# A load of 17 registers per turn split into a load of 16 and a load of one

## The edit

In the turns that need a node block, the load of 17 consecutive words becomes a load of 16 words followed by a load of one word into `node_reg`. The same words reach the same registers. The load after the last turn reads the same word as before, through the new helper argument.

```diff
             def load_blocks(k, c, node):
-                regs = blk_regs + [node_reg] if node else blk_regs
-                dve.load(regs, tbrow[32 * k:32 * k + 1, bass.ds(c * ENTRY, len(regs))])
-
-            def load_node(k):
-                dve.load([node_reg], tbrow[32 * k:32 * k + 1, TURNS * ENTRY + BODY:(TURNS + 1) * ENTRY])
+                dve.load(blk_regs, tbrow[32 * k:32 * k + 1, bass.ds(c * ENTRY, BODY)])
+                if node:
+                    load_node(k, c)
+
+            def load_node(k, c):
+                dve.load([node_reg], tbrow[32 * k:32 * k + 1, bass.ds(c * ENTRY + BODY, 1)])
...
-                load_node(HALF[L])
+                load_node(HALF[L], TURNS)
...
-                load_node(0)
+                load_node(0, TURNS)
```

## The computation

```python
x = _layernorm(x + relu(segment_sum(all_msg[rel_type, src] * norm * gate, dst)))      # L0
x = _layernorm(x + segment_sum((x @ W.T + b)[src], dst))                              # L1
x = _layernorm(x + layer2(x, edge_attr, src, dst))     # L2: two products per edge, gate, sum, norm
for W, b, g, beta in ((W0, b0, g0, beta0), (W1, b1, g1, beta1)):                      # L3, L4
    h = (x3 + segment_sum(x3[dst], src) / deg) @ W.T + b
    x3 = silu(norm(h) * g + beta)
```

## The kernel as it stood

| what | value |
|---|---|
| median of 3 runs | 7908.59 us |
| profiled execution, its own time | 7922.67 us |
| its span in the trace | 7920.9 us |
| busy: PE, POOL (GpSimd), DVE, ACT | 67%, 63%, 53%, 28% |
| chain that ended last: PE, issue, POOL, DVEq, DMA, DVE | 31%, 17%, 14%, 13%, 11%, 11% |
| of that chain, line 757 on DVEq (the load) | 10% |
| loads of line 757 | 260, median 3.826 us, shortest 1.105 us, longest 4.275 us |

### Its profile

One profiled execution on the slowest core, in us unless ns is written; L12 is line 12 of the kernel. 1 busy time (PEld: TensorE's weight loads), 2 busy tenths in 40 slices (PEclk: granted clock), 3 DMA queues, 4 the chain that ended last, 5 costly groups with the idle time before them and its releaser, 6 DMA issues.

```text
span 7920.9 us, 128626 instructions
## 1 busy us (share of the span) xinstructions
PE 5270.3 (67%) x22602; PEld 3729.4 (47%) x22602; DVE 4214.5 (53%) x11705; ACT 2184.2 (28%) x4501; POOL 5008.0 (63%) x5181
## 2 busy tenths in 40 slices
PE   6999356565000566667999999999766666566565
PEld 3444233333000334335888888888534343333343
DVE  7700366565000455555666666666555555566665
ACT  3445011111000000002655555555311111133332
POOL 0477677776777777775444444444577777677775
PEclk9999677777555787888999999999877777676776
DMA  6454344444000344445554545555433334433434
GB/s 175 140 155 151 77 110 109 110 110 95 4 3 3 103 116 115 116 117 116 138 131 127 128 125 130 130 129 130 104 108 107 109 108 107 95 111 111 113 110 92
DMA packets 806730, 865.05 MB, mean 109 GB/s; under 512 B 582365, under 2 KB 627251, under 8 KB 794021
## 3 DMA queue, kind: packets, MB, share of 16 engines
q0 software_dynamic: 251904, 656.71, 31.8%
q1 hardware_dynamic: 498374, 60.19, 5.3%
q10 hardware_dynamic: 56412, 147.72, 5.0%
HBM read 713.27 MB, written 148.72 MB: 109 GB/s over the span
## 4 chain that ended last, share of the span: by engine, by line
PE 31%; issue 17%; POOL 14%; DVEq 13%; DMA 11%; DVE 11%; SPq 2%; ACT 1%; POOLq 0%; ACTq 0%
PE ps L1369 17%; POOL r_src L428 11%; DVEq L757 10%; PE ps L1451 4%; DVE acc L790 3%; PE ps L1462 3%; DMA arena<-t_rel,rec 2%; DMA arena<-t_h,rec 2%; POOL arena L452 2%; DMA arena<-t_x,rec 2%; DMA rec<-r_dst 2%; DVE onehot L783 2%; DMA arena<-t_y,rec 2%; PE ps L1387 2%; DVE acc L1010 1%
## 5 line engine op out<-in xcount | busy, mean ns | idle before, releaser
L1369 PE MATMUL ps<-arena,onehot 128*128 128x256 f32 (+1 forms) x4992 | 1886.4, 508 | 1866.9 <-DVE onehot L783 865.7
L1369 PEld LDWEIGHTS ps<-arena,onehot 128*128 128x128 f32 x4992 | 1094.9, 245 | 2579.0 <-issue 1795.3
L790 DVE TENSOR_TENSOR acc<-acc,ps 128x256 f32 (+1 forms) x3328 | 1396.8, 420 | 1035.7 <-PE ps L1369 977.5
L452 POOL DMA_INDIRECT arena<-t_pg,rec x832 | 803.1, 965 | 1080.4 <-DMA rec<-r_dst 489.1
L783 DVE TENSOR_SCALAR onehot<-lane,rec 128x128 f32<-128x128 f32 x2496 | 719.6, 301 | 1187.0 <-DMA rec<-r_src 612.0
L428 POOL DMA_INDIRECT r_src<-scat x800 | 949.9, 1187 | 515.6 <-issue 509.5
L452 POOL DMA_INDIRECT arena<-t_y,rec x832 | 792.9, 953 | 351.1 <-issue 179.9
L452 POOL DMA_INDIRECT arena<-t_rel,rec x832 | 791.8, 952 | 320.8 <-issue 189.6
L452 POOL DMA_INDIRECT arena<-t_x,rec x832 | 792.4, 952 | 294.5 <-issue 168.1
L452 POOL DMA_INDIRECT arena<-t_h,rec x832 | 792.1, 952 | 289.5 <-issue 202.8
L1369 PE MATMUL ps<-arena,early 128*128 128x256 f32 x1664 | 622.7, 505 | 512.9 <-DVE early L780 259.6
(11 more groups left out here) (185 smaller groups left out, 8673.1 us busy)
## 6 DMA issues: line engine op xcount, KB each, us to landing
t_rel<-arena ACTq DMA_DIRECT2D x98, 1024.0 KB, 4.1
rec<-r_dst SPq DMA_DIRECT2D x1664, 3.0 KB
early<-in_edge_attr SPq DMA_DIRECT2D x832, 32.0 KB
arena<-t_rel,rec POOLq DMA_INDIRECT x832
arena<-t_h,rec POOLq DMA_INDIRECT x832
arena<-t_pg,rec POOLq DMA_INDIRECT x832
arena<-t_x,rec POOLq DMA_INDIRECT x832
arena<-t_y,rec POOLq DMA_INDIRECT x832
```

Of the source, the lines that this page charges most:

```text
L452: pool.indirect_dma_start(out=G[:, s, 0:width], out_offset=None, in_=table, in_offset=bass.IndirectOffsetOnAxis(ap=r[:, column:column + 1] ...
L790: V.tensor_tensor(a, a, bank[:, 0:width], ALU.add).then_inc(done[L], 1)
L1369: T_.matmul(ps[j % 4][:, 0:width], rows_of, G[:, j % U, 0:width], start=True, stop=True).then_inc(summed[L], 1)
```

## On the chip

The edit cost 0.52% of the run time.

The changed kernel takes 7951.42 us (median of 5 runs, 7948.52 to 7957.5) where the kernel before, in 5 runs, takes 7911.84 (7903.19 to 7914.43). The ratio is 1.0052, with a 95% interval of 1.0038 to 1.0067: slower by about 40 us (30 to 53 by the interval). The profiled execution has a span of 7955.7 us against 7920.9, 34.8 us more.

What follows compares the result with a forecast made beforehand. GpSimd's 16 gathers, 20.0 us, were taken to pace a turn in layers 0, 1, 3 and 4. About 0.22 us in each of 235 turns is 51 us; about 60% passing, 30 us, gives 7938 us, range 7912 to 7968.

Steps and rivals of the forecast that it cites:

- What bounds a turn: Layers 0, 1, 3 and 4: GpSimd's 16 gathers take 20.0 us; the rest is mostly gathers waiting for DVE's adds.
- No gain from the short load: Load at each turn's head: 16 words keep the same start, so the split saves nothing from the slow case, 3.63 us.
- guess of 0.1 us for address and issue: Second load instruction in each split turn: another 0.1 us, within about 0.22 us added per turn.
- How much passes: In 235 turns of five layers, about 60% of 51 us added was to reach the end, 30 us.
- The threshold: Turns with the short load, one in four: no stall to lengthen; in turns that already stall, extra time passes nearly whole.
- The way to the other side: Gathers swallow nearly all added time, about 7912 us; chance 0.29 for within 0.2%, 0.05 for faster by over 0.2%.
- the ring of gathers: The 8 buffers between GpSimd's gathers and DVE, whose slack could absorb added time; waits for DVE sum to 113 us of 1000.

## Afterwards

### Why the prediction was nearly right, and what its size missed

The measured outcome, 40 us slower, has one main cause: the split lengthens the stretch at the head of each turn in which DVE does nothing, by about 0.2 us, and in three turns of four that runs on, nearly whole, into gathers that wait for DVE to free a buffer. In the layers that GpSimd paces, what the gathers of 46 turns each waited beyond the usual 0.30 us grew from 151 to 184 us, in as many waits (158) as before. With the same loads, but the single word moved to the end of the turn before in these layers, the cost was gone (1.0002).

- **What bounds a turn.** The prediction said that GpSimd's 16 gathers, 20.0 us, pace a turn in layers 0, 1, 3 and 4, and that the rest is waits for DVE's adds. That held: GpSimd's idle time before the gathers of these layers grew by 35.4 us, the span by 34.8, as close as that partly by chance.
- **No gain from the short load.** It said that a load's cost follows its start and that 16 words from the same start stay slow. Right: 17 words took 3.83 us, 16 take 3.62, and the single word 0.31 with 0.13 for address and gaps, so 4.06. Its guess of 0.1 us for address and issue was close. With each turn's words padded from 17 to 20, so that all start on a multiple of 16 bytes, no load of 17 took over 1.73 us and the kernel with one load fell by 2.1%, to 7721 us.
- **How much passes: the term that was mis-sized.** The prediction took 60% of 51 us, 30 us. Measured are 40 us by the medians and 35 by the spans of one execution each, 68 to 78%; the interval of the ratio, 30 to 53 us, has the forecast 30 at its edge, so that it was too low is likely and not certain. From the starts of the loads in the traces, means over layers 0, 1, 3 and 4: in the three turns of four with a slow load the time from the load to the first one-hot matrix grew from 4.17 to 4.39 us and the turn from 21.32 to 21.52; in the fourth the head grew from 1.70 to 1.85 us and the turn from 20.16 to 20.21. With the 16 words in four loads of 4, the slow turns have 5.01 us at the head and take 22.13, and the fourth has 2.56 and takes 20.27. So where a gather waits already, added time passes at 0.9 to 1; where none waits, little of it does. The prediction said both of these, and three turns of four that pass whole would give about 75%; it took 60% without working it out.
- **The threshold.** With the padding, no turn has a slow load, and the same split cost 2.5 us (7723.7 against 7721.1), within the spread, though the head grew by 0.14 us. That shows that a further load is not dear in itself.
- **Place, not number.** With the single word loaded one turn ahead, late in the turn, in layers 0, 1, 3 and 4, the kernel took 1.0002 of the time before, and with that in layers 0, 1 and 3 alone 0.9981 (0.9972 to 0.9990). The first of these had been expected at about 30 us below the kernel before. In layer 4 the late load stood behind a chain of statistics, in 0.90 us of idle DVE ahead of an add whose product was there, which cost some 7 us by the waits of the gathers; and layer 2 kept the split. With one load of 17 in layers 4 and 2, the late word in the other three brought 17.5 us, where 18 were expected.
- **The way to the other side**, that the ring of gathers swallows nearly all of it, held only in the fourth turns and in the padded kernel. Its premise was misread too: of the 113 us in 1000 that gathers were said to wait for DVE, most are usual gaps of 0.30 us. Only about 34 us are beyond them. Few as they are, these waits took up the added time: each of them became longer.

The Trainium skill's page "Runtime: NRT & Kernel Launch", in its section on instruction fetch mechanics, gives a register load about 200 ns for each register, even in bulk; it speaks of the loads that the runtime puts in. The slow loads here agree: 3.62 us for 16 and 0.31 for one is 0.22 us for each further register. The aligned ones do not: 1.10 us for 16. By that page alone every load of 16 would take 3.2 us, an estimate, and the padding would change nothing; the runs decide against it.

Left open: what layer 2 adds. There the load stands in the middle of the turn, and the time moves with TensorE's granted clock. Its 46 turns between the sixth load and the last took 1750.5 us at a granted clock of 0.96 before and 1752.1 at 0.97 after; on the other chips they took 1736.5 at 0.98 with one load of 17, and 1748.6 at 0.97 and 1742.5 at 0.98 with the split. At 0.98 the split is thus 6.0 us longer, out of the 10 that 47 turns of 0.22 us would add. With the 31 us by which the same turns of the other four layers grew, this comes near the 40 us of the medians. The two spans, 34.8 us apart, compare layer 2 at two clocks and so probably show too little of it. With four loads of 4 it took 1780 at 0.97. No run changed layer 2 alone.

### What to carry to other kernels

A register load that stands between the last add of a turn and its first operation is a stall of the engine: price it by its start and its words from the trace, look whether the engine that paces the turn is made to wait by it, and in the turns where that engine waits already, take what it adds as nearly whole (0.9 to 1 here); in those where it does not, as next to nothing. A load whose word is needed later belongs where the engine already waits for another one, and it has to be looked up for each loop where that is. Words that are loaded each turn are best laid out so that each turn's first one stands on a multiple of 16 bytes; here that was worth 2.1%, far more than any of the splits tried here.

### What the runs showed of the hardware

The time of a register load from SBUF depends on its start and its words; of words, 1, 4, 16 and 17 were measured. From a start on a multiple of 16 bytes, one word takes 0.31 to 0.32 us, 4 words 0.34, 16 words 1.10 and 17 words 1.35: about 0.25 us for each further group of 16 bytes. From another start, one word takes 0.31 us, 4 take 0.97, 16 take 3.62 and 17 take 3.83: about 0.22 us for each further word. The page "SBUF — State Buffer" of the Trainium skill, under the first door (the DMA port swizzle), has lines of 16 bytes in this memory; whether the load fetches by such lines no run here shows.
